# Attention scores: two fp32r products on the whole array, or plain fp32 products on its two 64-row halves

## The chip, the cores and the metric

The kernel runs on the eight cores of one Trainium2 chip. Each core computes one of eight sequences on its own; the cores exchange nothing. The time is the device time of the slowest core in microseconds. A profile is one execution, seen on its slowest core. Its span runs from that core's first instruction to its last.

## The reference

For each sequence of 256 tokens with 128 features there are four stages, and each adds its result to x: multi-query attention "a" with 16 heads of 64, an expert layer, a causal attention "b", and the same expert layer again. The change lies within attention a alone:

```python
kv = x @ Wkv;  k, v = kv[..., :64], kv[..., 64:]     # one key and value head for all 16 query heads
q  = layer_norm(x) @ Wq                              # 16 heads of 64
k, v = concat(null_k, k), concat(null_v, v)          # 2 null keys ahead: 258 keys
q, k = l2norm(q) * q_scale, l2norm(k) * k_scale
sim  = q @ k.T * 8                                   # masked: causal, but the first 64 are free
out  = softmax(sim) @ v;  out = out @ Wout
```

## The kernel before, in words

**Units of work.** The 16 heads are 8 pairs and 4 quads. The 258 keys are three blocks of 128, 128 and 2. The first 254 queries are called MAIN and the last two are the ends. The scores are computed with keys on partitions, in 13 jobs (`JOBS`). For each quad there are two "wide" jobs, one for each pair, with key block 0 against 254 queries of two heads. One "late" job follows, with key block 1 against 128 queries of four heads. A last job, "ends", takes the last two queries of all heads against all three key blocks.

**From a projection to scores.** TensorE projects a quad of queries (`project_queries`, two matmuls on 256 columns). ScalarE squares it (`query_square`) and VectorE sums it (`query_sums`, `query_squares`). GpSimd takes the power -0.5 (`query_norms`) and VectorE scales (`queries_scaled`). TensorE then transposes it with four matmuls (`transpose_queries`), into the PSUM bank `tr` for even quads and `yb` for odd ones. After this the 64 features of the even head of a pair lie on partitions 0 to 63, and those of the odd head on 64 to 127. ScalarE rounds each half to fp32r into `q2` (`query_rounded`, two copies of 64 partitions). VectorE writes what the rounding left, the rest, on the other 64 partitions (`query_rests`, two subtractions). The transposed keys, which stand twice, once on each half of the partitions, are rounded and their rest is taken in the same way (`key_rounded`, `key_rests`). A product `k_hi` times `q2` over 128 rows is thus k_hi(q_hi + q_rest), and one with `k_lo` is added to it. A job is two such matmuls of 508 or 512 columns into one bank of PSUM. Five banks serve in turn (`JOB_BANKS`).

**From scores to heads.** ScalarE takes the exponential of a job (`exps`) and GpSimd sets the masked part to zero (`mask`). TensorE weighs the values (`weigh`, `weigh_ends`). In `weigh` each product is split into two column halves of the array (`halves`), each with 64 stationary columns. VectorE divides by the sums (`heads_normed`), TensorE transposes (`transpose_heads`), VectorE copies (`heads_take`), and TensorE projects out (`project_out`).

**What sets the order.** Every engine works through its own list, which is written out by hand, and waits on semaphores. TensorE's list is: transposes of quad 0 and of the keys, projection of quad 3, four idle matmuls (`spin`), scores of quad 0, transposes of quad 1, weigh 0, scores of quad 1, transposes of quads 2 and 3, weigh 1, scores of quad 2, transposes of heads 0, scores of quad 3, ends, weigh 2, transposes of heads 1, weigh the ends, gate sums, and weigh 3 (with the transposes of heads 2 and of the ends in its middle). The projections out follow, with the transposes of heads 3 behind the first of them. GpSimd's list is: norms of quads 0, 1 and 2 with the key norms between, the masks of the first three jobs, norms of quad 3, and then the other masks.

Of the kernel before, what the change touches and what calls it, by code (L numbers as in the profile page):

```python
# [66 lines left out]
JOB_BANKS = [1, 0, 4, 1, 0, 2, 3, 1, 0, 2, 3, 1, 0]  # L67
# [21 lines left out]
def hybrid_layer(nc, x_in, head_in, kvw_in, wq_in, wout_in, late_in, half_in, sdn_in, out):  # L89
    ctx = ExitStack()  # L90
    with ctx:
# [6 lines left out]
        def sem(name):  # L98
# [17 lines left out]
        s_kT_psum, s_k_hi, s_k_lo = sem("kT_psum"), sem("k_hi"), sem("k_lo")  # L116
        s_q_psum, s_qsq, s_ss_raw, s_ss, s_rn, s_qn, s_qT_psum, s_q_hi, s_q_lo = [
            sem(n) for n in ("q_psum", "qsq", "ss_raw", "ss", "rn", "qn", "qT_psum", "q_hi", "q_lo")]
# [81 lines left out]
        k_hi = sb("k_hi", [P, BLOCKS, P], F32R)  # L200
        k_lo = sb("k_lo", [P, BLOCKS, P], F32R)
# [5 lines left out]
        q2 = sb("q2", [P, PAIRS, 2, SEQ], F32R)  # L207
# [5 lines left out]
        rd_ends = sb("rd_ends", [P, 2])  # L213
        on_ends = sb("on_ends", [P, 2, DH])
# [34 lines left out]
        ring = [bank(f"ring{i}") for i in range(RING)]  # L249
# [3 lines left out]
        ends_out = yb[0:PAIRS * ENDS, 0:2 * VW].rearrange("p (s v) -> p s v", s=2)  # L253
# [3 lines left out]
        job_banks = ring + [tr]  # L257
        y_banks = [(yb[:, 0:P], ring[3][:, 0:P])] + [(tr[:, 0:P], yb[:, 0:P])] * 3
        unit_banks = [two[:, 0], two[:, 1], ring[3][:], ring[2][:], ring[1][:], ring[0][:]]
        shared_banks = [ring[1][:, 0:SEQ], ring[0][:, 0:SEQ]]  # L260
        q_banks = [two[:, 0], two[:, 1], ring[2][:], ring[3][:]]
# [126 lines left out]
        def _(dve):  # L388
# [54 lines left out]
            def key_vars():  # L443

                dve.wait_ge(s_var_psum, 1)
                dve.wait_ge(s_ld_kvw, 16)
                tt(key_var[:], yb[:, 0:BLOCKS], field(kvw, KVW_AT, "key_eps"), ALU.add).then_inc(s_key_var, 1)
                dve.wait_ge(s_key_var, 1)
                ts(key_floor[:], key_var[:], L2_FLOOR2, None, ALU.mult).then_inc(s_key_floor, 1)
# [50 lines left out]
            def query_rests(g):  # L500
                src = (tr, yb)[g % 2][:].rearrange("p (j q) -> p j q", j=2)
                for s in range(2):
                    dve.wait_ge(s_q_hi, 2 * g + s + 1)
                    own, other = slice(s * DH, s * DH + DH), slice(DH - s * DH, 2 * DH - s * DH)
                    last = tt(q2[other, 2 * g:2 * g + 2, s, :], src[own], q2[own, 2 * g:2 * g + 2, s, :].bitcast(F32), ALU.subtract)  # L505
                last.then_inc(s_q_lo, 1)

            def key_rests():
                dve.wait_ge(s_k_hi, 1)
                dve.wait_ge(s_qk_scale, 1)  # L510
                nc.vector.scalar_tensor_tensor(k_lo[:], ring[0][:, 0:3 * P].rearrange("p (b k) -> p b k", b=BLOCKS), qk_scale[:],  # L511
                                               k_hi[:].bitcast(F32), op0=ALU.mult, op1=ALU.subtract).then_inc(s_k_lo, 1)

# [8 lines left out]
            def heads_take(g):  # L522
                dve.wait_ge(s_oT_psum, g + 1)
                nc.vector.tensor_copy(oT[:, 2 * g:2 * g + 2, 0:MAIN],  # L524
                                      tr[:, 0:2 * MAIN].rearrange("p (j q) -> p j q", j=2)).then_inc(s_oT, 1)

            def ends_normed():
                n = PAIRS * ENDS
                dve.wait_ge(s_pv_ends, 1)
                nc.vector.reciprocal(rd_ends[0:n], ends_out[:, :, DH]).then_inc(s_rd_ends, 1)  # L530
                dve.wait_ge(s_rd_ends, 1)
                tt(on_ends[0:n], ends_out[:, :, 0:DH], rd_ends[0:n].unsqueeze(2).to_broadcast([n, 2, DH]), ALU.mult).then_inc(s_on_ends, 1)

            def ends_take():
                dve.wait_ge(s_oT_ends_psum, 1)
                nc.vector.tensor_copy(oT[:, :, MAIN:], ring[3][:, 0:PAIRS * ENDS].rearrange("p (c q) -> p c q", q=ENDS)).then_inc(s_oT_ends, 1)
# [36 lines left out]
            ts(gate_sums[:], ring[2][:, 0:EXPERTS], 0.5, None, ALU.mult).then_inc(s_gate_sums, 1)  # L573
# [9 lines left out]
            def experts(n, order=range(TILES)):  # L583
# [38 lines left out]
                for k in range(RING):  # L622
                    g = ring[k][:].rearrange("p (e q) -> p e q", e=2)
# [111 lines left out]
        def _(act):  # L735
# [22 lines left out]
            def query_rounded(g):  # L758
                act.wait_ge(s_qT_psum, g + 1)
                src = (tr, yb)[g % 2][:].rearrange("p (j q) -> p j q", j=2)  # L760
# [4 lines left out]
            def key_rounded():  # L765
                act.wait_ge(s_kT_psum, 1)
                act.wait_ge(s_qk_scale, 1)
                activate(k_hi[:], ring[0][:, 0:3 * P].rearrange("p (b k) -> p b k", b=BLOCKS), ACT.Copy, scale=qk_scale[:]).then_inc(s_k_hi, 1)

            def exps(j):  # L770
                job, src = JOBS[j], job_banks[JOB_BANKS[j]]
                act.wait_ge(s_sim, j + 1)
                if job[0] == "wide":
                    activate(p0[:, job[1]], src[:, 0:2 * MAIN].rearrange("p (s q) -> p s q", s=2), ACT.Exp,  # L774
                             bias=shift[:]).then_inc(s_exp, 1)
                elif job[0] == "late":
                    activate(p1[:, 2 * job[1]:2 * job[1] + 2].rearrange("p c s q -> p (c s q)"), src[:], ACT.Exp, bias=shift[:]).then_inc(s_exp, 1)
                else:
                    n = HEADS * ENDS
                    activate(p_ends[:, 0:2].rearrange("p b s c q -> p (b s c q)"), src[:, 0:2 * n], ACT.Exp, bias=shift[:])  # L780
                    activate(p_ends[0:ENDS, 2].rearrange("p s c q -> p (s c q)"), src[0:ENDS, 2 * n:3 * n], ACT.Exp,
# [41 lines left out]
            UP_BANKS = [two[:, 0], two[:, 1], ring[1][:], ring[2][:], two[:, 0], two[:, 1]]  # L823
# [42 lines left out]
        def _(pe):  # L866
# [32 lines left out]
            def transpose_queries(g):  # L899
                pe.wait_ge(s_qn, g + 1)  # L900
                if g >= 2:
                    pe.wait_ge(s_q_lo, g - 1)
                if g == 2:
                    pe.wait_ge(s_exp, JOB_BANKS.index(4) + 1)
                for j in range(2):
                    for t in range(TILES):
                        at = j * SEQ + t * P
                        last = nc.tensor.transpose((tr, yb)[g % 2][:, at:at + P], qn[:, g, t, j * P:(j + 1) * P], ident)  # L908
                last.then_inc(s_qT_psum, 1)

            both_parts = ((k_hi, s_k_hi), (k_lo, s_k_lo))

            def sims(j):
                job, dst = JOBS[j], job_banks[JOB_BANKS[j]]
                before = [i for i in range(j) if JOB_BANKS[i] == JOB_BANKS[j]]
                if before:
                    pe.wait_ge(s_exp, before[-1] + 1)
# [431 lines left out]
```

## Time and profile before

| what | value |
|---|---|
| median of 3 runs (lowest, highest) | 72.6 us (72.55, 72.9) |
| the profiled execution's own time | 72.81 us |
| its span, slowest core | 71.1 us |
| spans of the eight cores | 70.1 to 71.1 us |
| mean granted TensorE clock of that core | 0.994 |

The profiled execution took 72.81 us in all, so 1.7 us lie around the span. It is 0.2 us above the median. Times in rows are microseconds from the start of the span. A matmul's recorded duration runs from its dispatch to its modelled end, so matmuls of one stream overlap, and the distance between their starts is the rate. "PEld" is the weight load. `128*64` after the names is the stationary operand (rows by columns), and `128x65 f32` is the moving operand. A merged row ("x4") runs from the first start to the last end.

### The profile page before, as it was taken

Reading aid. Unit: us, or ns where it says so; the run is one execution under the profiler, and the core shown is the slowest. Engines: PE = TensorE matmul, PEld = TensorE weight load, DVE = VectorE, ACT = ScalarE, POOL = GpSimd, SP = SyncE. Lnnn points to the kernel's source line nnn. Section 1 sums busy time; section 2 is a strip of 40 time slices with the busy share of each in tenths; the row PEclk is TensorE's granted clock in tenths of the full one; section 3 lists DMA queues with packets and bytes.
Section 4 is the critical chain, followed back from the end, with each engine's and each line's share of the span. In section 5 each row is a group of like instructions: output and inputs, shape, how many; then the busy total and the mean of one; then the engine's idle time right before and its main releaser. Section 6 shows DMA issues by size and latency. Waiting matters only on the chain.

```text
span 71.1 us, 1598 instructions; the slowest of 8 cores (70.1 to 71.1 us)
## 1 busy us (share of the span) xinstructions
PE 61.5 (86%) x593; PEld 48.8 (69%) x593; DVE 44.6 (63%) x148; ACT 32.5 (46%) x80; POOL 25.1 (35%) x55
## 2 busy tenths in 40 slices
PE   3995799969997979999999998999968999899720
PEld 2453698856676867896899965877946866677410
DVE  0060578499669499919463179699572456879930
ACT  0700325875963998983000034288301371467800
POOL 5300329799593903970000037600040000529300
PEclk9999999999999999999999999999999999999997
DMA  0738049999612344100000000000000000000002
GB/s 0 97 89 281 15 125 288 222 119 187 139 40 53 90 90 97 37 17 0 9 0 0 0 0 5 5 0 9 0 0 0 0 0 0 0 0 0 9 0 74
DMA packets 3384, 3.73 MB, mean 52 GB/s; under 512 B 432, under 2 KB 2736, under 8 KB 3376
## 3 DMA queue, kind: packets, MB, share of 16 engines
q1 hardware_dynamic: 2800, 2.50, 13.8%
q0 software_dynamic: 144, 0.85, 7.7%
q10 hardware_dynamic: 432, 0.27, 1.4%
q8 instruction: 5, 0.08, 0.5%
q14 instruction: 3, 0.02, 0.1%
HBM read 4.34 MB, written 0.13 MB: 63 GB/s over the span
## 4 chain that ended last, share of the span: by engine, by line
PE 65%; DMA 8%; ACT 8%; DVE 7%; issue 4%; POOL 2%; ACTq 1%; DVEq 0%
PE ring L868 24%; PE two L868 16%; PE yb L868 8%; DMA head<-in_head 8%; PE tr L868 5%; ACT hq L860 3%; PE tr L987 3%; PE ring L1114 3%; DVE q L505 2%; PE tr L908 1%; POOL rstd L301 1%; DVE hv L710 1%; ACT p L774 1%; DVE k_lo L511 1%; ACT q L763 1%
## 5 line engine op out<-in xcount | busy, mean ns | idle before, releaser
L868 PE MATMUL ring<-idle 128*128 128x256 bf16 x65 | 10.8, 305 | 1.4 <-DVE idle L420 1.1
L301 POOL TENSOR_TENSOR rstd<-ve,neghalf 128x2 f32<-128x2 f32 x3 | 2.1, 704 | 24.5 <-DVE ve L405 24.5
L868 PEld LDWEIGHTS ring<-idle 128*128 128x128 bf16 x65 | 6.8, 109 | 3.3 <-DVE idle L420 1.1
L315 POOL TENSOR_TENSOR rn<-ss,neghalf 128x8 f32<-128x8 f32 x4 | 6.6, 1646 | 1.8 <-DVE ss L492 1.8
L868 PE MATMUL two<-vals,p 128*64 128x65 f32 x192 | 6.9, 225 | 0.2 <-POOL p L326 0.2
L868 PEld LDWEIGHTS two<-vals,p 128*64 128x64 f32 x192 | 6.1, 137 | 0.8 <-issue 0.5
L774 ACT ACTIVATE p<-ring,shift 128x508 f32<-128x508 f32 x8 | 5.1, 683 | 2.9 <-PE ring L868 2.8
L326 POOL TENSOR_SCALAR_AFFINE_SELECT p<-p 128x128 f32<-128x128 f32 (+1 forms) x16 | 4.4, 297 | 5.1 <-ACT p L774 5.0
L868 PE MATMUL ring<-q,k_hi 128*128 128x508 f32 (+3 forms) x14 | 5.2, 381 | 1.0 <-issue 1.0
L868 PE MATMUL ring<-q,k_lo 128*128 128x508 f32 (+3 forms) x14 | 4.9, 372 | 0.1
L802 ACT COPY x_sb<-ring 128x128 f32<-128x128 f32 x1 | 0.3, 266 | 8.2 <-PE ring L868 8.2
L524 DVE COPY oT<-tr 128x508 f32<-128x508 f32 x4 | 2.7, 681 | 2.0 <-PE tr L987 2.0
L868 PEld LDWEIGHTS ring<-q,k_hi 128*128 128x128 f32 (+1 forms) x14 | 2.5, 181 | 1.6 <-issue 1.2
L505 DVE TENSOR_TENSOR q<-yb,q 64x512 fp32r<-64x512 f32 x4 | 2.8, 688 | 1.3 <-ACT q L763 1.3
L505 DVE TENSOR_TENSOR q<-tr,q 64x512 fp32r<-64x512 f32 x4 | 2.8, 688 | 1.0 <-ACT q L763 0.9
L868 PE MATMUL two<-wq,xgT 128*128 128x256 f32 x8 | 2.2, 392 | 1.2 <-ACT xgT L745 1.2
L519 DVE TENSOR_TENSOR on<-two,rd 128x256 f32<-128x256 f32 x8 | 3.0, 419 | 0.1
L868 PE MATMUL ring<-wout,oT 128*128 128x128 f32 x16 | 3.1, 275 | 0.0
L868 PE MATMUL yb<-wout,oT 128*128 128x128 f32 x16 | 3.1, 275 | 0.0
L483 DVE TENSOR_REDUCE ss<-qsq 128x8 f32<-128x512 f32 x3 | 2.1, 684 | 1.6 <-ACT qsq L756 1.6
L868 PEld LDWEIGHTS ring<-q,k_lo 128*128 128x128 f32 (+1 forms) x14 | 2.5, 181 | 0.8 <-DVE k_lo L511 0.4
L821 ACT ACTIVATE hr<-two 128x512 bf16<-128x512 f32 x4 | 2.3, 596 | 1.5 <-PE two L868 1.4
(234 smaller groups left out, 156.6 us busy)
## 6 DMA issues: line engine op xcount, KB each, us to landing
half<-in_half POOLq DMA_DIRECT2D x1, 832.0 KB, 11.7
wq<-in_wq SPq DMA_DIRECT2D x2, 256.0 KB, 5.8
wout<-in_wout SPq DMA_DIRECT2D x1, 512.0 KB, 7.0
wdn_wide<-in_half SPq DMA_DIRECT2D x8, 64.0 KB, 2.3
late<-in_late SPq DMA_DIRECT2D x1, 396.0 KB, 5.1
wdn_wide<-in_half SPq DMA_DIRECT2D x8, 24.0 KB, 2.2
kvw<-in_kvw ACTq DMA_DIRECT2D x1, 129.5 KB, 6.2
sdn<-in_sdn SPq DMA_DIRECT2D x1, 128.0 KB, 6.9
```

Of the source, the lines that this page charges most:

```text
L301: nc.gpsimd.tensor_tensor(rstd[:], ve[:], neghalf[:, 0:TILES], ALU.pow).then_inc(s_rstd, 1)
L315: nc.gpsimd.tensor_tensor(rn[:, g].rearrange("p t h -> p (t h)"), ss[:, g, 1].rearrange("p t h -> p (t h)"), neghalf[:], ALU.pow).then_inc ...
L326: last = nc.gpsimd.affine_select(out=part, in_=part, compare_op=ALU.is_ge, fill=0.0, base=base, pattern=[[0, 2], [step, n]], channel_multi ...
L505: last = tt(q2[other, 2 * g:2 * g + 2, s, :], src[own], q2[own, 2 * g:2 * g + 2, s, :].bitcast(F32), ALU.subtract)
L519: last = tt(on[:, g, t], heads_out[:, t, :, 0:DH], rd[:, g, t].unsqueeze(2).to_broadcast([P, 4, DH]), ALU.mult)
L524: nc.vector.tensor_copy(oT[:, 2 * g:2 * g + 2, 0:MAIN], tr[:, 0:2 * MAIN].rearrange("p (j q) -> p j q", j=2)).then_inc(s_oT, 1)
L774: activate(p0[:, job[1]], src[:, 0:2 * MAIN].rearrange("p (s q) -> p s q", s=2), ACT.Exp, bias=shift[:]).then_inc(s_exp, 1)
L821: activate(hr[:, 2 * u - 2:2 * u, :], UP_BANKS[i].rearrange("p (a b) -> p a b", a=2), ACT.Relu).then_inc(s_relu, 1)
L860: activate(hq[:, BLOCK_UNITS[u][0]:BLOCK_UNITS[u][-1] + 1, :], hv[:, BLOCK_UNITS[u][0]:BLOCK_UNITS[u][-1] + 1, :], ACT.Square).then_inc(s_ ...
L868: return nc.tensor.matmul(out_, lhsT, rhs, start=start, stop=stop, skip_group_check=True)
L987: last = nc.tensor.transpose(tr[:, at:at + n], src, ident[0:n, 0:n])
L1114: last = nc.tensor.transpose((ring[k] if e != 1 else ring[3])[:, at:at + P], gate_w[:, t, e:e + 1].to_broadcast([P, P]), ident)
```

## The change

Queries and keys are no longer rounded. One ScalarE copy per quad takes the transposed queries to `qT` (`queries_turned`), and one takes the keys to `kT` (`keys_turned`). VectorE's rests are gone. A job is now one fp32 product for each head of a pair, over 64 rows of the array: head s uses partitions 64s to 64s+63 of `kT` and `qT` and its own bank. Four banks are paired into two buffers of two banks (`score_banks`). Job j uses buffer j % 2, so it waits for the exponential of job j-2. The projections of quads 2 and 3 share the bank `yb`, and the queries are always transposed in `tr`. The ends are weighed in one product per key block with 32 stationary columns, and their heads come back in two copies. The order on TensorE is different: each quad's scores have the next quad's transposes ahead of the late job, the projection of quad 3 lies behind the scores of quad 0, weigh g stands behind the scores of quad g+1, and the ends job stands behind weigh 2.

```diff
-            def query_rounded(g):
+            def queries_turned(g):
                 act.wait_ge(s_qT_psum, g + 1)
-                src = (tr, yb)[g % 2][:].rearrange("p (j q) -> p j q", j=2)
-                for s in range(2):
-                    own = slice(s * DH, s * DH + DH)
-                    nc.scalar.copy(q2[own, 2 * g:2 * g + 2, s, :], src[own]).then_inc(s_q_hi, 1)
+                nc.scalar.copy(qT[:, 2 * g:2 * g + 2, :], tr[:].rearrange("p (j q) -> p j q", j=2)).then_inc(s_qT, 1)
...
             query_squares(2)
-            query_rests(0)
-            key_rests()
             queries_scaled(1)
             values()
+            queries_scaled(2)
             query_sums(3)
             query_squares(3)
-            query_rests(1)
-            queries_scaled(2)
             queries_scaled(3)
             heads_normed(0)
-            query_rests(2)
-            query_rests(3)
...
-            query_rounded(0)
-            key_rounded()
-            query_square(QUADS - 1)
-            act.wait_ge(s_shift, 1)
-            for j in range(3):
-                exps(j)
-            query_rounded(1)
-            for j in range(3, 6):
-                exps(j)
-            query_rounded(2)
-            query_rounded(3)
-            for j in range(6, len(JOBS)):
+            queries_turned(0)
+            keys_turned()
+            act.wait_ge(s_shift, 1)
+            exps(0)
+            exps(1)
+            queries_turned(1)
+            exps(2)
+            query_square(QUADS - 1)
+            exps(3)
+            exps(4)
+            queries_turned(2)
+            exps(5)
+            exps(6)
+            exps(7)
+            queries_turned(3)
+            for j in range(8, len(JOBS)):
                 exps(j)
...
+                job, dst = JOBS[j], score_banks[j % 2]
+                pe.wait_ge(s_kT, 1)
+                if j >= 2:
+                    pe.wait_ge(s_exp, j - 1)
+                pe.wait_ge(s_qT, QUADS if job[0] == "ends" else job[1] + 1 if job[0] == "late" else job[1] // 2 + 1)
+                for s in range(2):
+                    rows = slice(s * DH, s * DH + DH)
+                    if job[0] == "wide":
+                        last = mm(dst[:, s, 0:MAIN], kT[rows, 0, :], qT[rows, job[1], 0:MAIN])
+                    elif job[0] == "late":
+                        last = mm(dst[:, s, 0:2 * P], kT[rows, 1, :], qT[rows, 2 * job[1]:2 * job[1] + 2, KEYS0:MAIN])
+                    else:
+                        n = PAIRS * ENDS
+                        for b in range(BLOCKS):
+                            keys = P if b < 2 else ENDS
+                            last = mm(dst[0:keys, s, b * n:(b + 1) * n], kT[rows, b, 0:keys], qT[rows, :, MAIN:])
                 last.then_inc(s_sim, 1)
...
             def weigh_ends():
+                pe.wait_ge(s_qT, QUADS)
                 pe.wait_ge(s_mask, JOBS.index(("ends",)) + 1)
-                n = PAIRS * ENDS
-                for s in range(2):
-                    for b in range(BLOCKS):
-                        keys = P if b < 2 else ENDS
-                        last = mm(ends_out[:, s], p_ends[0:keys, b, s].rearrange("p c q -> p (c q)"), vals[0:keys, b],
-                                  b == 0, b == BLOCKS - 1)
+                for b in range(BLOCKS):
+                    keys = P if b < 2 else ENDS
+                    last = mm(ends_out, p_ends[0:keys, b].rearrange("p s c q -> p (s c q)"), vals[0:keys, b], b == 0, b == BLOCKS - 1)
...
             transpose_keys()
+            spin(SPINS_SIMS, ring[1])
+
+            def sims_of(g, between=lambda: None):
+                sims(JOBS.index(("wide", 2 * g)))
+                sims(JOBS.index(("wide", 2 * g + 1)))
+                between()
+                sims(JOBS.index(("late", g)))
+
+            sims_of(0, between=lambda: transpose_queries(1))
+            pe.wait_ge(s_qn, QUADS - 1)
             project_queries(3)
-            spin(SPINS_SIMS, ring[1])
...
-            sims_of(0)
-            transpose_queries(1)
+            sims_of(1, between=lambda: transpose_queries(2))
             weigh(0)
-            sims_of(1)
-            transpose_queries(2)
-            transpose_queries(3)
+            sims_of(2, between=lambda: transpose_queries(3))
             weigh(1)
-            sims_of(2)
             transpose_heads(0)
             sims_of(3)
+            weigh(2)
             sims(JOBS.index(("ends",)))
-            weigh(2)
             transpose_heads(1)
             weigh_ends()
```

## Rows read from the trace of the kernel before

**Rows 1.** The page's busy times: us, share of the span, instructions.

```profile
PE 61.5 (86%) x593; PEld 48.8 (69%) x593; DVE 44.6 (63%) x148; ACT 32.5 (46%) x80; POOL 25.1 (35%) x55
```

**Rows 2.** Chain in order of time: start us, us, what.

```profile
16.61 0.63 DVE k_lo L511
...
19.34 1.82 PE two L868 x48
21.17 0.54 issue
...
25.78 0.48 issue
```

**Rows 3.** Windows: us, busy of each engine, granted clock, DMA share, GB/s.

```profile
26.30:40.60 14.30, 14.30 (x181) 12.50 (x182) 8.16 (x22) 5.64 (x10) 3.73 (x11) 1.00 0.09 22
```

**Rows 4.** Timeline, 14 to 25 us: start us, us, engine, line, instruction.

```profile
14.58 1.19 ACT L763 CAST q<-tr 64x512 fp32r<-64x512 f32 x2 [0.71 <-PE tr L908]
15.49 1.03 PE L868 MATMUL ring<-wq,xgT 128*128 128x256 f32 x4
15.79 0.58 ACT L768 ACTIVATE k_hi<-ring,qk_scale 128x384 fp32r<-128x384 f32 x1
16.71 0.48 PE L868 MATMUL ring<-q,k_hi 128*128 128x508 f32 x1
17.29 0.50 PE L868 MATMUL ring<-q,k_lo 128*128 128x508 f32 x1
17.63 0.40 PE L868 MATMUL ring<-q,k_hi 128*128 128x508 f32 x1
17.86 0.39 PE L868 MATMUL ring<-q,k_lo 128*128 128x508 f32 x1
17.89 1.26 ACT L774 ACTIVATE p<-ring,shift 128x508 f32<-128x508 f32 x2 [0.73 <-PE ring L868]
19.04 0.69 ACT L777 ACTIVATE p<-tr,shift 128x512 f32<-128x512 f32 x1
...
20.21 1.39 DVE L505 TENSOR_TENSOR q<-yb,q 64x512 fp32r<-64x512 f32 x2 [1.26 <-ACT q L763]
```

**Rows 5.** Timeline of TensorE: an fp32 projection, its first instruction, then all four.

```profile
12.21 0.38 PE L868 MATMUL ring<-wq,xgT 128*128 128x256 f32 x1
12.21 1.03 PE L868 MATMUL ring<-wq,xgT 128*128 128x256 f32 x4
```

**Rows 6.** Timeline of TensorE: transposes, then column halves, fp32 and bf16.

```profile
23.63 0.60 PE L908 MATMUL yb<-shift_ident,qn 128*128 128x128 f32 x4
24.16 0.28 PE L868 MATMUL two<-vals,p 128*64 128x65 f32 x2
24.16 1.62 PE L868 MATMUL two<-vals,p 128*64 128x65 f32 x48
46.90 0.41 PE L868 MATMUL ring<-xsT,half 128*64 128x256 bf16 x4
```

**Rows 7.** Timeline, 29 to 36 us: the ends, and weigh 3.

```profile
29.75 0.26 PE L868 MATMUL ring<-q,k_hi 128*128 128x32 f32 x1
29.86 0.26 PE L868 MATMUL ring<-q,k_lo 128*128 128x32 f32 x1
30.59 0.33 ACT L780 ACTIVATE p_ends<-ring,shift 128x64 f32<-128x64 f32 x1
31.37 0.31 POOL L334 TENSOR_SCALAR_AFFINE_SELECT p_ends<-p_ends 2x32 f32<-2x32 f32 x1
32.27 1.16 PE L868 MATMUL yb<-vals,p_ends 128*16 128x65 f32 x12
33.68 0.69 PE L868 MATMUL two<-vals,p 128*64 128x65 f32 x16
...
35.00 0.69 DVE L524 COPY oT<-tr 128x508 f32<-128x508 f32 x1 [1.05 <-PE tr L987]
35.60 0.16 DVE L536 COPY oT<-ring 128x16 f32<-128x16 f32 x1
```

More of the change, by code:

```diff
@@ L246, in hybrid_layer @@
         probT = sb("probT", [P, 3 * P])
-        ring = [bank(f"ring{i}") for i in range(RING)]
+        score_banks = [bank(f"scores{i}", (P, 2, 512)) for i in range(2)]
+        ring = [score_banks[i // 2][:, i % 2] for i in range(RING)]
         two = bank("two", (P, 2, 512))
@@ L766, in key_rounded, with keys_turned @@
+            def keys_turned():
                 act.wait_ge(s_kT_psum, 1)
                 act.wait_ge(s_qk_scale, 1)
[L768 removed]
+                activate(kT[:], ring[0][:, 0:3 * P].rearrange("p (b k) -> p b k", b=BLOCKS), ACT.Copy, scale=qk_scale[:]).then_inc(s_kT, 1)
             def exps(j):
[L771 removed]
+                job, src = JOBS[j], score_banks[j % 2]
@@ L821, in experts @@
                     activate(hr[:, 2 * u - 2:2 * u, :], UP_BANKS[i].rearrange("p (a b) -> p a b", a=2), ACT.Relu).then_inc(s_relu, 1)
-            UP_BANKS = [two[:, 0], two[:, 1], ring[1][:], ring[2][:], two[:, 0], two[:, 1]]
+            UP_BANKS = [two[:, 0], two[:, 1], ring[1], ring[2], two[:, 0], two[:, 1]]
             experts(0)
@@ L907, in transpose_queries @@
                         at = j * SEQ + t * P
-                        last = nc.tensor.transpose((tr, yb)[g % 2][:, at:at + P], qn[:, g, t, j * P:(j + 1) * P], ident)
+                        last = nc.tensor.transpose(tr[:, at:at + P], qn[:, g, t, j * P:(j + 1) * P], ident)
                 last.then_inc(s_qT_psum, 1)
-            both_parts = ((k_hi, s_k_hi), (k_lo, s_k_lo))
             def sims(j):
[L914 to L917, printed above, removed]
-                elif JOB_BANKS[j] in (2, 3):
-                    pe.wait_ge(s_qn, JOB_BANKS[j] + 1)
-                if job[0] == "wide":
-                    pe.wait_ge(s_q_lo, job[1] // 2 + 1)
-                    for keys, ready in both_parts:
-                        pe.wait_ge(ready, 1)
-                        last = mm(dst[:, 0:2 * MAIN], keys[:, 0, :], q2[:, job[1], :, 0:MAIN], keys is k_hi, keys is k_lo)
-                elif job[0] == "late":
-                    pe.wait_ge(s_q_lo, job[1] + 1)
-                    late_q = q2[:, 2 * job[1]:2 * job[1] + 2, :, KEYS0:MAIN].rearrange("p c s q -> p (c s) q")
-                    for keys, _ in both_parts:
-                        last = mm(dst[:], keys[:, 1, :], late_q, keys is k_hi, keys is k_lo)
-                else:
-                    pe.wait_ge(s_q_lo, QUADS)
-                    n = HEADS * ENDS
-                    for b in range(BLOCKS):
-                        rows = P if b < 2 else ENDS
-                        for keys, _ in both_parts:
-                            last = mm(dst[0:rows, b * n:(b + 1) * n], keys[:, b, 0:rows],
-                                      q2[:, :, :, MAIN:].rearrange("p c s q -> p s c q"), keys is k_hi, keys is k_lo)
@@ L998, in project_out @@
                     pe.wait_ge(s_ld_wout, 16)
-                    pe.wait_ge(s_oT_ends, 1)
+                    pe.wait_ge(s_oT_ends, 2)
+                    pe.wait_ge(s_exp, JOBS.index(("late", QUADS - 1)) + 1)
                     for t in range(TILES):
@@ L1063, in _ @@
             pe.wait_ge(s_consts, 4)
-            pe.wait_ge(s_exp, JOBS.index(("wide", 7)) + 1)
-            mm(ring[2][:, 0:EXPERTS], ones[:], lt("gate")).then_inc(s_gate_sums_psum, 1)
+            mm(ring[0][:, 0:EXPERTS], ones[:], lt("gate")).then_inc(s_gate_sums_psum, 1)
             def transpose_rest():
@@ L1115, in spread @@
                         last.then_inc(s_g_psum, 1)
-                banks = [two[:, 0], two[:, 1], ring[1][:], ring[2][:], two[:, 0], two[:, 1]]
+                banks = [two[:, 0], two[:, 1], ring[1], ring[2], two[:, 0], two[:, 1]]
                 def up(i):
```

111 lines of the change are left out of this document (47 added, 64 removed).

## The prediction

> **What bounds the kernel now.** I read the page's busy times first. TensorE is busy for 61.5 of 71.1 us, VectorE for 44.6, ScalarE for 32.5 [rows 1]. That makes TensorE a suspect and no more, so the chain in order of time came next [rows 2]. Up to 26.3 us the chain changes engine: the key rests on VectorE stand in it (0.63 us at 16.61), and TensorE sits idle twice for about half a microsecond (0.54 at 21.17, 0.48 at 25.78). The trace calls that "issue". In TensorE's list these are the scores of quads 1 and 2, which wait for VectorE's query rests: the rests that start at 20.21 end at 21.60, just ahead of 21.70 [rows 4]. From 26.3 us to the end of attention a, TensorE is busy for 14.30 of 14.30 us at a granted clock of 1.00, which is its 2.4 GHz level [rows 3]. So there are two regimes. Up to 26.3 us the rounding chain and TensorE share the bound; after it, every 0.1 us that TensorE gains or loses is 0.1 us of the kernel. The stages behind attention a are untouched apart from names of banks, so I compare when weigh 3 starts, 33.68 us [rows 7], and carry the difference to the end.
>
> **Prices.** A plain fp32 product of 256 columns is two instructions, dispatched 0.215 us apart: (1.03 - 0.38) / 3 [rows 5]. The last outlives its streaming by a tail of 0.38 - 0.215 = 0.17. An fp32r product of 508 columns is one instruction and 0.235 apart (17.63 to 17.86), so a job costs 0.47 now [rows 4].
>
> A job afterwards is two fp32 products of 254 or 256 columns, four instructions. If the halves of the array work side by side this is 2 x 0.215 = 0.43; one after the other it is 0.86. No row shows row halves. The nearest rows are column halves: weigh has 48 instructions of 65 fp32 columns in 1.62 - 0.17 us, 0.030 each, where 65 columns alone would need 0.215 x 65/256 = 0.055. The bf16 halves do four matmuls of 256 columns in 0.41 us, and the first two instructions of a weigh start within 0.01 us of one another [rows 6]. I take 0.43 and keep 0.86 as the other end.
>
> A change of the way in which the array is split costs time. The transposes ahead of weigh 1 stop streaming at 23.63 + 0.60 - 0.17 = 24.06 and weigh 1 starts at 24.16 [rows 6], 0.10 later, and then its first weights are not hidden; weight-bound matmuls of 128 columns stand 0.11 apart (29.75 to 29.86) [rows 7]. I take 0.15, with 0.10 and 0.21 as ends. For going between the whole array and two row halves no row exists, so its lower end is zero.
>
> The Trainium skill's page TensorEngine Tiling (Array Packing), section Tiling Modes, says that changing the tiling mode, and not just the tile, drains TensorE. By that rule every boundary below is charged, as I do; without it the sum would lose the part for row halves, and that is the first rival. The 0.10 us above agrees with it for column halves, and no run yet shows row halves.
>
> **What is gained, part by part.**
> Start: ScalarE's copy of quad 0 is one of about 0.59 instead of two (1.19 at 14.58), and the keys are ready at 15.79 + 0.58 = 16.37, so scores start at 16.43 instead of 16.71 [rows 4]: 0.28.
> Key rests: the second matmul came 0.58 behind the first (16.71, 17.29) where 0.235 was due [rows 4]: 0.34.
> Query rests: weigh 0 stops streaming at 19.34 + 1.82 - 0.17 = 20.99 and scores begin at 21.71; weigh 1 at 24.16 + 1.62 - 0.17 = 25.61, scores at 26.26 [rows 2, 6]. With about 0.06 of first weights each, 0.78 + 0.71 = 1.49 goes.
> Weigh 0 took 1.82 against 1.62 for weigh 1, a wait for masks [rows 2, 6]: 0.20.
> Twelve jobs at 0.43 instead of 0.47: 0.48.
> Ends weighed by 6 instructions instead of 12 (12 take 1.16 - 0.17 us, about 0.09 each [rows 7]): 0.54.
> Sum 3.33. VectorE also loses four pairs of 1.39 us of rests and the key rests; beyond the stalls named, this is off the path.
>
> **What is lost.**
> Projection of quad 3: it ran at 15.49, under the rounding of keys and queries [rows 4]. It now waits for quad 2 to be scaled (both use `yb`) and stands behind quad 0's scores with nothing beside it: 4 x 0.215 = 0.86. If it hid completely, this would be 0.
> Ends scores: 12 instructions instead of 6. Those with 128 weights stand 0.11 apart [rows 7]; I take eight of these and four short ones at 0.03, so 1.00 against 0.50: 0.50. If the halves load weights side by side it is nearly 0.
> Boundaries: the new order runs whole array, row halves, whole array within every quad. From the first scores to weigh 3, I count 17 on the path (transposes 1, late 0, projection 3, wide 2; transposes 2, late 1, weigh 0, wide 4; transposes 3, late 2, weigh 1, transposes of heads 0, wide 6, weigh 2, ends, gate, weigh 3). Before there are 7 beside those that the two stalls covered (weigh 0, 1, 2, transposes of heads 1, ends' weighing, gate, weigh 3). Ten more at 0.15: 1.50, between 0 and 2.1.
> Two buffers: job j waits for the exponential of job j-2. Between wide jobs and late job of quads 0 to 2 the transposes cover this. In quad 3 nothing does: late 3 waits for wide 6 to finish (0.43 + 0.17 = 0.60), the exponential (0.69 [rows 4]) and two handovers of 0.05, 1.40 in all, while the two wide jobs occupy TensorE for 0.86: 0.54. Weigh 2 and all behind it wait too.
> Ends behind weigh 2: now their exponentials and mask are hidden by weigh 2. Afterwards only the transposes of heads 1 stand between. From the end of streaming: tail 0.17, two exponentials of 0.46 together (30.59 to about 31.05), mask 0.31 [rows 7], three handovers 0.15, 1.09 in all. The cover is four transposes, 0.60 - 0.17 = 0.43 [rows 6]: 0.65. Queued behind this wait are the gate sums, weigh 3 and all projections.
> Sum 4.05.
>
> At nothing I cost three edits. Exponentials read two banks at the same number of elements (0.58 apart now, 1.26 for two [rows 4]). ScalarE has about 0.4 us to spare ahead of each job that needs its copy. Quad 3's norms on GpSimd now hold the masks of quad 1 until about 24.5 us, while weigh 1 comes at about 25.6. The ends' heads return in two copies of 0.16 behind one of 0.69 [rows 7], 1.0 us beside the second part of weigh 3, 32 x 0.030 = 0.97; uncovered, the first projection out would be up to 0.2 late.
>
> **Sum.** 4.05 - 3.33 = 0.7 us later at weigh 3. The profiled execution took 72.81 us in all, so it would take 73.5; the median of the runs is 0.2 lower, 72.6, which gives 73.3.
>
> **Rivals.**
> *Row halves need no drain (faster).* Nine of the 17 boundaries are between the whole array and row halves without a column split. If those are free, 9 x 0.15 = 1.35 goes: 72.6 + 0.7 - 1.35 = 71.95, and 71.5 if the ends' weights load side by side as well. It decides below about 0.07 us per boundary. For it: no row shows such a drain. Against it: the column split has 0.10 or more.
> *Halves overlap only from the second instruction.* The program order is first half a, b, then second half a, b. If the second half cannot start before b of the first is dispatched, every unbroken run of score jobs has a lead and a tail with one half idle, 0.215 for each. There are eight runs: +1.7, which gives 75.0. Against it: weigh has the same order, and its first two instructions start together [rows 6], though the records cannot tell which half they belong to. The Trainium skill, TensorE: Matmul & The Clock Gate, Part 3, says matmuls start and end in program order; by that rule this rival holds and the sum would be its 75.0.
> *Row halves run one after the other*, so the change does not do what it says: 12 x 0.43 = 5.2 more, less 0.4 since late 3 then hardly waits: 78.1. Against it are the column halves.
>
> **How the numbers follow.** The forecast has 0.42, with 72.6 to 74.0 as its own range (boundary cost 0.10 to 0.21, and the ends). Free row boundaries have 0.27, the lead and tail 0.2, no overlap 0.07, and 0.04 is left. The range is 71.6 to 75.2: about a tenth lies above it (no overlap and the edge of the lead and tail) and nearly as much below. 0.5% is 0.36 us, about what a measurement of this kernel can tell from no change. Faster takes the free boundaries and little else, 0.28; same takes the low end of the forecast and the edge of that rival, 0.16; slower has the rest, 0.56.
>
> **What would show it.** In the profile afterwards: four score instructions of a job over 0.43 us rather than 0.64 or 0.86; gaps of 0.15 between transposes and late jobs; the projection of quad 3 at about 18.5 us; a gap of 0.5 ahead of late 3 and 0.6 ahead of the ends' weighing; weigh 0 at about 21.8, weigh 1 at 25.6, weigh 2 at 29.7, weigh 3 at 34.4 us. Boundaries far from 0.15 or a job far from 0.43 would break the sum; the waits on quad 3 and on the ends hold in either case.

## The result, and the profile after

The changed kernel takes 3.6% longer. Its ratio to the kernel before is 1.036 (95% interval 1.029 to 1.042), which is 75.2 us against 72.6. Its four runs have a median of 76.05 us; the ratio leaves out the two slowest, 76.34 and 81.39 us, which lie over 1.5% above the fastest. The direction was as forecast, but the forecast size was 0.7 us and the measured one is 2.6.

The busy times of the page, to be held against [rows 1]:

```profile
PE 65.8 (89%) x617; PEld 51.2 (69%) x617; DVE 39.0 (53%) x140; ACT 30.3 (41%) x76; POOL 25.0 (34%) x55
```

VectorE lost 5.6 us and ScalarE 2.2, and TensorE gained 4.3 (this page is of core 4, where part of that is a lower clock). The spans and clocks of the cores say more. Before, the cores lay between 70.1 and 71.1 us, with no clock under 0.986.

```profile
core 0: 73.1 us, clock 0.970
core 1: 72.2 us, clock 1.000
core 2: 71.2 us, clock 0.997
core 3: 72.1 us, clock 1.000
core 4: 74.0 us, clock 0.954
core 5: 73.4 us, clock 0.970
core 6: 71.3 us, clock 0.996
core 7: 71.1 us, clock 0.989
```

Three cores have a lower clock, and they are the three slowest. So there are two costs, one on every core and one on some.

**The cost on every core.** Cores start at different times because their loads land at different times. I therefore measure each core from the dispatch of its first query projection. The eight cores then agree within about 0.15 us, apart from two whose start was 0.2 us late.

| from the first projection, us | before | after, cores 1, 2, 3, 7 |
|---|---|---|
| first scores | 9.13 | 8.74 |
| weigh 3 | 26.10 | 27.34 |
| first projection out (x added) | 28.55 | 29.88 |
| first idle matmul behind the projections out | 33.12 | 34.41 |

A core whose clock stays up is 1.3 us late at the end of attention a. TensorE on core 2, whose first projection starts at 6.44, from its timeline (left out are score and weigh rows of the same kind):

```profile
15.18 1.13 PE L852 MATMUL scores<-qT,kT 64*128 64x254 f32 x8 [0.23 <-ACT kT L747]
16.24 0.66 PE L892 MATMUL tr<-shift_ident,qn 128*128 128x128 f32 x4
16.83 0.70 PE L852 MATMUL scores<-qT,kT 64*128 64x256 f32 x4
17.46 1.13 PE L852 MATMUL yb<-wq,xgT 128*128 128x256 f32 x4
18.52 1.13 PE L852 MATMUL scores<-qT,kT 64*128 64x254 f32 x8
...
26.76 1.13 PE L852 MATMUL scores<-qT,kT 64*128 64x254 f32 x8
28.29 0.70 PE L852 MATMUL scores<-qT,kT 64*128 64x256 f32 x4 [0.40 <-issue]
28.93 1.62 PE L852 MATMUL two<-vals,p 128*64 128x65 f32 x48
30.48 1.42 PE L852 MATMUL scores<-qT,kT 64*128 64x16 f32 x12
31.82 0.66 PE L959 MATMUL yb<-shift_ident,on 126*128 126x126 f32 x4
32.92 0.61 PE L852 MATMUL tr<-vals,p_ends 128*32 128x65 f32 x6 [0.44 <-POOL p_ends L332]
33.47 0.39 PE L852 MATMUL scores<-late,ones 128*128 128x8 f32 x2
33.79 0.69 PE L852 MATMUL two<-vals,p 128*64 128x65 f32 x16
```

Eight score instructions, two jobs, take 1.13 us in one merged row. The tail is 0.38, so they are dispatched 0.107 us apart, half of the 0.215 of a whole-array product [rows 5]. The halves do work side by side. From the start of two jobs to the next dispatch it is 1.06 us (15.18 to 16.24), though, where 2 x 0.43 = 0.86 is streaming: 0.20 for the boundary. A late job occupies 0.63 (16.83 to 17.46), again 0.20 more than its 0.43. Other boundaries are cheaper. The transposes ahead of a late job occupy 0.59 (16.24 to 16.83), 0.16 more than their 0.43, and weigh 2 occupies 1.55 (28.93 to 30.48), 0.10 more than its 1.45. Both forecast waits are there. TensorE's records leave 0.40 free ahead of the late scores of quad 3 and 0.44 ahead of the ends' weighing. Counted as the forecast counts, from the end of streaming, they are 0.67 each (28.29 - 26.76 - 0.86, and 32.92 - 31.82 - 0.43). The twelve instructions of the ends' scores last 1.34 us up to the next dispatch (30.48 to 31.82).

**The cost on some cores.** Here is core 4, the slowest, in windows around the ends' weighing (us, busy time of PE, PEld, DVE, ACT and POOL, then the granted clock, the DMA share and GB/s):

```profile
32.50:33.00 0.50, 0.20 (x4) 0.24 (x4) 0.50 (x1) 0.50 (x1) 0.15 (x1) 1.00 0.00 0
33.00:33.25 0.25, 0.25 (x6) 0.16 (x3) 0.08 (x1) 0.25 (x1) 0.00 (x0) 0.82 0.00 0
33.25:33.50 0.25, 0.25 (x3) 0.07 (x2) 0.00 (x0) 0.25 (x1) 0.00 (x0) 0.50 0.00 0
36.50:37.00 0.50, 0.50 (x14) 0.50 (x14) 0.47 (x3) 0.00 (x0) 0.00 (x0) 0.50 0.00 0
```

The clock is 1.00 until just behind the wait. Then it is 0.50, which is the 1.2 GHz level of the two, for about 6.8 us, until 40.0. On cores 0 and 5 it falls later, 1.2 us behind the wait and within weigh 3, and stays at 0.50 for about 3.4 us. What ran in this stretch shows the price:

```profile
32.80 0.72 PE L852 MATMUL tr<-vals,p_ends 128*32 128x65 f32 x6 [0.44 <-POOL p_ends L332]
33.98 1.14 PE L852 MATMUL two<-vals,p 128*64 128x65 f32 x16
35.04 1.11 PE L959 MATMUL yb<-shift_ident,on 126*128 126x126 f32 x4
36.27 2.00 PE L852 MATMUL two<-vals,p 128*64 128x65 f32 x32
```

The same 16 instructions of weigh 3 took 0.69 us on core 2, and here they take 1.14. On core 4 the idle matmul behind the projections out comes at 37.20 us from the first projection instead of 34.41, so it lost 2.8. Cores 0 and 5 are 1.6 late (36.00 and 35.97); 0.2 of this is their late start and 1.4 the clock. The span of the slowest core is the kernel's time, so one falling core in eight is enough. The execution of 76.34 us, which the ratio leaves out, has mean clocks of 0.954 to 0.968 on four cores, where the two counted ones have 0.954 to 0.973 on three. It looks like more of the same, so the ratio is rather too low than too high.

### The profile page after: what moved, and what is told of

Read it like the earlier page. It is cut to its first block, busy times and chain, and to the rows that moved or that the text cites. A ratio compares the mean times of both kernels' runs of the same rounds, so it can differ in the third digit from the quotient of the medians.

```text
span 74.0 us, 1639 instructions; the slowest of 8 cores (71.1 to 74.0 us)
## 1 busy us (share of the span) xinstructions
PE 65.8 (89%) x617; PEld 51.2 (69%) x617; DVE 39.0 (53%) x140; ACT 30.3 (41%) x76; POOL 25.0 (34%) x55
## 4 chain that ended last, share of the span: by engine, by line
PE 71%; ACT 10%; DVE 6%; DMA 4%; issue 4%; POOL 1%; DVEq 0%
PE scores L852 32%; PE two L852 17%; PE tr L852 5%; PE yb L852 4%; DMA x_sb<-in_x 4%; ACT hq L844 3%; PE yb L959 3%; PE scores L1085 3%; PE tr L892 2%; ACT qsq L735 2%; PE scores L996 1%; POOL rstd L299 1%; DVE hv L692 1%; ACT qsq L738 1%; ACT kT L747 1%
## 5 line engine op out<-in xcount | busy, mean ns | idle before, releaser
L852 PE MATMUL scores<-idle 128*128 128x256 bf16 x76 | 12.2, 301 | 1.4 <-DVE idle L418 1.1
L852 PEld LDWEIGHTS scores<-idle 128*128 128x128 bf16 x76 | 7.9, 108 | 3.7 <-DVE idle L418 1.1
L852 PE MATMUL scores<-qT,kT 64*128 64x254 f32 (+3 forms) x60 | 8.7, 373 | 0.6 <-issue 0.4
L852 PEld LDWEIGHTS scores<-qT,kT 64*128 64x128 f32 (+1 forms) x60 | 5.2, 178 | 2.7 <-issue 1.8
L753 ACT ACTIVATE p<-scores,shift 128x508 f32<-128x508 f32 x8 | 5.0, 681 | 4.5 <-PE scores L852 4.4
L508 DVE COPY oT<-yb 128x508 f32<-128x508 f32 x4 | 2.7, 686 | 4.9 <-PE yb L959 4.9
L852 PE MATMUL scores<-wout,oT 128*128 128x128 f32 x32 | 4.3, 291 | 0.0
L852 PEld LDWEIGHTS scores<-wout,oT 128*128 128x128 f32 x32 | 4.2, 211 | 0.0
L959 PE MATMUL yb<-shift_ident,on 126*128 126x126 f32 (+1 forms) x16 | 3.0, 320 | 0.0
L755 ACT ACTIVATE p<-scores,shift 128x512 f32<-128x512 f32 x4 | 2.8, 693 | 0.3 <-PE scores L852 0.3
```

What stands on the lines that cost most here:

```text
L508: nc.vector.tensor_copy(oT[:, 2 * g:2 * g + 2, 0:MAIN], yb[:, 0:2 * MAIN].rearrange("p (j q) -> p j q", j=2)).then_inc(s_oT, 1)
L753: activate(p0[:, job[1]], src[:, :, 0:MAIN], ACT.Exp, bias=shift[:]).then_inc(s_exp, 1)
L852: return nc.tensor.matmul(out_, lhsT, rhs, start=start, stop=stop, skip_group_check=True)
L959: last = nc.tensor.transpose(yb[:, at:at + n], src, ident[0:n, 0:n])
```

## The experiments

All distances are from the dispatch of a core's first query projection, on cores whose clock stays up. "Falls" counts the cores whose granted clock goes to 0.50 behind the ends, out of the eight of the profiled execution. "Low" counts the cores with a mean clock under 0.98 in all executions that the ratio rests on; a mean does not tell where the clock was low, but a core that falls behind the ends has 0.954 to 0.970 in these profiles.

| kernel | weigh 3 | idle matmul | falls | low | ratio to before (95%) |
|---|---|---|---|---|---|
| before | 26.10 | 33.12 | 0 | 0 of 48 | 1 |
| changed | 27.34 | 34.41 | 3 | 6 of 16 | 1.036 (1.029 to 1.042) |
| ends ahead of weigh 2 | 26.77 | 33.84 | 0 | 0 of 32 | 1.014 (1.005 to 1.023) |
| changed, wait filled | 27.40 | 34.47 | 0 | 1 of 24 | 1.024 (1.014 to 1.033) |
| before, ends behind weigh 2 | 26.71 | 33.73 | 2 | 4 of 24 | 1.015 (1.006 to 1.024) |
| projection 3 early | 26.93 | 34.00 | 4 | 11 of 24 | 1.039 (1.028 to 1.049) |
| heads 0 between | 26.87 | 33.94 | 3 | 3 of 8 | one run, 75.5 us |
| three edits together | 25.78 | 32.84 | 0 | 0 of 64 | 0.993 (0.989 to 0.997) |
| and whole-array ends | 25.34 | 32.41 | 0 | 0 of 88 | 0.992 (0.989 to 0.994) |

### Ends ahead of weigh 2

```diff
-            weigh(2)
             sims(JOBS.index(("ends",)))
+            weigh(2)
```

> The changed kernel with one edit: the ends' scores stand ahead of weigh 2 again, as before the change, so that weigh 2 hides their exponentials and mask. Marks are distances from the dispatch of the first query projection on the same core: weigh 3 at 26.10 before the change and 27.34 after it, the first idle matmul behind the last projection out at 33.12 and 34.41, on cores whose clock stays at 1.00. Theory (the wait ahead of the ends' weighing costs its own length and, on some cores, the clock: after it the granted clock fell to 0.50 on three of eight cores): weigh 3 at 26.7 to 26.8, no core falls to 0.50 behind the ends, slowest core 72.6 + 0.65 = 73.2 to 73.5 us. Rival (the clock falls because the scores occupy half of the array's rows at a time, wherever the wait is): weigh 3 gains the same 0.6, but two or three cores still fall, and the slowest core takes 74.5 us or more.

Weigh 3 came at 26.77 and no core fell. The order cost 0.57 us of schedule: 0.51 at the wait (the transposes of heads 1 now occupy 0.59 instead of 1.10), and most of the rest is a boundary less, since the ends' scores follow other row-half scores. TensorE goes from weigh 2 straight through (timeline of core 0):

```profile
27.99 1.97 PE L852 MATMUL scores<-qT,kT 64*128 64x256 f32 x16 [0.40 <-issue]
29.88 1.62 PE L852 MATMUL two<-vals,p 128*64 128x65 f32 x48
31.43 0.66 PE L959 MATMUL yb<-shift_ident,on 126*128 126x126 f32 x4
32.02 0.64 PE L852 MATMUL tr<-vals,p_ends 128*32 128x65 f32 x6
```

The row halves are all still there. The rival, which blames the clock on them, needed two or three falling cores, and there are none. The other wait of 0.40 us, ahead of the late scores of quad 3, is still there (the first row), and the clock of all eight cores stays at 1.00 over it. The kernel before has waits of 0.54 and 0.48 us as well [rows 2], and a clock of 1.00 on all eight cores from 17 to 30 us. So a short wait alone does not take the clock. The ratio of 1.014 is 73.6 us, a little above the expected 73.2 to 73.5. The marks give +0.7 us, 1.010, and lie inside the interval.

### The wait filled with idle matmuls

```diff
             transpose_heads(1)
+            pe.wait_ge(s_qT, QUADS)
+            spin(5, tr)
             weigh_ends()
```

> The changed kernel with five idle bf16 matmuls of 256 columns (0.107 us apart, 0.54 in all) between the transposes of heads 1 and the ends' weighing. They fill the 0.44 us in which TensorE is idle there and change no wait: weigh 3 should stay at 27.3 to 27.4 from the first projection. Theory (the idle stretch takes the clock): no core falls to 0.50, the slowest core takes 72.6 + 1.3 = 73.9 us. Rival (the light scores before it, or the row halves, take it): cores still fall as in the changed kernel, 75.2 us.

This run separates the length of the wait from the idleness in it. Weigh 3 stayed where it was (27.40, 0.06 later), the light scores and row halves ahead of it stayed too, and no core fell in the profiled execution. The timeline and one window of core 0:

```profile
32.66 0.66 PE L959 MATMUL yb<-shift_ident,on 126*128 126x126 f32 x4
33.15 0.71 PE L852 MATMUL tr<-idle 128*128 128x256 bf16 x5
33.79 0.64 PE L852 MATMUL tr<-vals,p_ends 128*32 128x65 f32 x6
```

```profile
34.00:36.00 2.00, 2.00 (x29) 1.54 (x26) 0.47 (x4) 0.49 (x1) 0.00 (x0) 1.00 0.04 8
```

Between the changed kernel and this one, at the same schedule, lie 1.036 and 1.024. The slowest core of the profiled execution has a span of 72.1 instead of 74.0 us. The filling does not remove the fall altogether. In another counted execution core 0 had a mean clock of 0.968 and the longest span, 73.0 us, and in one that is not counted two cores had 0.968. This is 1 of 24 cores (3 of 32 with the last) against 6 of 16 in the changed kernel, and it may be why the ratio is above the 1.018 that was expected. The light scores ahead of the gap may thus have a part in it; the idle stretch has the larger one.

### The kernel before with its ends behind weigh 2

```diff
-            sims(JOBS.index(("ends",)))
             weigh(2)
+            sims(JOBS.index(("ends",)))
```

> The kernel before the change with one edit: the ends' scores stand behind weigh 2, as after the change; products stay fp32r on the whole array. Theory (wait and clock come from the order, not from the products): weigh 3 moves from 26.10 to about 26.7, and some cores fall to 0.50 behind it, which gives 73.2 us where none falls and about 74.5 in runs where some do. Rival (the row halves take the clock): weigh 3 moves by the same 0.6 and no core falls, 73.2 us.

Weigh 3 moved from 26.10 to 26.71 and two cores fell, in a kernel without a row-half product in its scores. The wait is 0.47 us here. Core 2, timeline and windows:

```profile
31.96 1.16 PE L868 MATMUL yb<-vals,p_ends 128*16 128x65 f32 x12 [0.47 <-POOL p_ends L334]
33.05 0.39 PE L868 MATMUL ring<-late,ones 128*128 128x8 f32 x2
33.37 1.09 PE L868 MATMUL two<-vals,p 128*64 128x65 f32 x16
```

```profile
32.00:33.00 1.00, 1.00 (x12) 0.62 (x12) 0.21 (x1) 0.78 (x1) 0.00 (x0) 1.00 0.00 0
34.00:35.00 1.00, 1.00 (x13) 0.88 (x10) 0.00 (x0) 0.00 (x0) 0.00 (x0) 0.50 0.00 0
```

The clock's fall can thus be put into the old kernel by order alone, and taken out of the new one by order alone or, for the most part, by filling the gap. The fallen cores lost about 1.46 us at the idle matmul (35.18 and 35.09, against 33.73 and 33.62).

### The projection of quad 3 ahead of the scores

```diff
-        q_banks = [two[:, 0], two[:, 1], yb[:], yb[:]]
+        q_banks = [two[:, 0], two[:, 1], yb[:], two[:, 0]]
...
             transpose_keys()
-            spin(SPINS_SIMS, ring[1])
+            project_queries(3)
...
-            pe.wait_ge(s_qn, QUADS - 1)
-            project_queries(3)
```

Its square moves ahead on ScalarE, its sums on VectorE, and its norms on GpSimd (behind the first mask). Weigh 0 waits for quad 3 to be scaled.

> The changed kernel with the projection of quad 3 moved ahead of the scores, into the bank of quad 0, in place of the four idle matmuls, where TensorE waits for the keys' copy anyway; its square, sums and norms move ahead with it, and weigh 0 waits for quad 3 to be scaled. Theory (the projection in the path costs 0.86 and the boundary that it adds 0.2): weigh 0 moves from 14.35 to 13.3, weigh 3 from 27.34 to 26.3. The wait ahead of the ends stays, so some cores still fall: 74.2 us. Rival (the projection is covered by the wait for the first exponential and moving it gains nothing, or the norms on GpSimd hold weigh 0): weigh 3 stays within 0.3 of 27.34.

The gain is 0.41 instead of the expected 1.06, between theory and rival. The timeline of core 2 tells where the rest went:

```profile
15.09 1.03 PE L851 MATMUL two<-wq,xgT 128*128 128x256 f32 x4
16.05 1.13 PE L851 MATMUL scores<-qT,kT 64*128 64x254 f32 x8
17.11 0.66 PE L891 MATMUL tr<-shift_ident,qn 128*128 128x128 f32 x4
17.69 0.70 PE L851 MATMUL scores<-qT,kT 64*128 64x256 f32 x4
18.73 1.24 PE L851 MATMUL scores<-qT,kT 64*128 64x254 f32 x8 [0.34 <-ACT qT L741]
```

The scores of quad 1 now wait 0.34 us for ScalarE's copy of quad 1. In the changed kernel the projection stood over that copy. So the projection was in the path but covered a wait that nobody saw. From the late scores of quad 0 to those of quad 1 it is now 1.04 us, 0.41 more than the 0.63 of a late job, and the two jobs behind take 1.18 instead of 1.06 for a reason that was not looked into. Another 0.12 went at the start, where the projection is longer than the hole it fills (first scores at 8.86, not 8.74). This accounts for the 1.06 expected: 0.41 + 0.12 + 0.12 + 0.41 gained. The ends' wait stayed, and four cores fell. The ratio is 75.4 us where 74.2 was expected, so that the kernel as a whole is not shown to be faster than the changed one.

### The transposes of heads 0 inside quad 3's scores

```diff
-            transpose_heads(0)
-            sims_of(3)
+            sims_of(3, between=lambda: transpose_heads(0))
```

> The changed kernel with the transposes of heads 0 moved from ahead of quad 3's wide scores to between them and the late scores, where TensorE waits 0.4 us for an exponential. Theory (the two buffers cost a wait of 0.54 there, and a boundary costs 0.15 to 0.25): the wait goes, one boundary comes, and weigh 3 moves from 27.34 to about 27.0 from the first projection. Rival (the boundaries weigh as much as the wait): weigh 3 stays at 27.3. The ends' wait stays, so that some cores' clocks still fall.

Weigh 3 came at 26.87, a gain of 0.47: the wait of two buffers for an exponential was real, and TensorE can spend it on transposes. The gain is what the forecast's count gives, 0.67 of wait less one boundary of 0.20. Three cores fell, as they should with the ends' wait in place.

### Halves and boundaries by themselves

The tail behind the last addition, in short (`halves_job` is one product of 256 columns on each row half, `columns` one on each column half, `whole` two whole-array products of 128 columns):

```diff
+            halves_job(8)
+            whole(8)
+            halves_job(8, False)
+            whole(8)
+            columns(8)
...
+            for _ in range(6):
+                halves_job()
+                whole()
+            for _ in range(6):
+                columns()
+                whole()
```

> The changed kernel with a tail of products behind its last addition, which go to banks nobody reads: eight pairs of fp32 products of 256 columns on the two row halves, then whole-array products of 128 columns, then eight such products on one half alone, whole-array ones, eight pairs on the two column halves, whole-array ones, six times one pair of row halves and two whole-array products in turn, and six times one pair of column halves and two whole-array products in turn. Its whole time is of no interest. If the halves work side by side, eight pairs take 8 x 0.43 = 3.4 us and eight products on one half alone 8 x 0.43 as well; one after the other the pairs would take 6.9. A round of one pair and two whole products holds 0.43 + 0.43 us of streaming; the forecast's 0.15 for a boundary gives 1.16 a round for rows and for columns, free row boundaries 0.86, and 0.25 for a boundary (as the changed kernel's score runs suggest, 1.06 where 0.86 was due) about 1.3 for rows.

Timeline of TensorE on core 7; `x32` is both halves eight times, the following `x16` one half eight times:

```profile
72.31 3.72 PE L852 MATMUL scores<-qT,kT 64*128 64x256 f32 x32
75.96 2.05 PE L852 MATMUL yb<-qT,kT 128*128 128x128 f32 x16
77.94 3.72 PE L852 MATMUL scores<-qT,kT 64*128 64x256 f32 x16
...
89.16 0.70 PE L852 MATMUL scores<-qT,kT 64*128 64x256 f32 x4
89.79 0.71 PE L852 MATMUL yb<-qT,kT 128*128 128x128 f32 x4
90.44 0.70 PE L852 MATMUL scores<-qT,kT 64*128 64x256 f32 x4
...
96.81 0.65 PE L852 MATMUL two<-qT,kT 128*64 128x256 f32 x4
97.39 0.71 PE L852 MATMUL yb<-qT,kT 128*128 128x128 f32 x4
98.03 0.65 PE L852 MATMUL two<-qT,kT 128*64 128x256 f32 x4
```

Two halves take exactly as long as one, 3.72 us. The rival with no overlap is dead, and so is the one with a lead and a tail of 0.215 in every run: both halves' row would then be 0.215 longer than one half's. A round of one pair and two whole products takes 1.28 us for rows (89.16 to 90.44) and 1.22 for columns (96.81 to 98.03). Of this, 0.43 + 0.43 is streaming, which leaves 0.42 and 0.36 for two boundaries: 0.21 each for row halves and 0.18 for column halves with a 256-column product. Free row boundaries are dead as well. Of the expected rounds, 1.3 was nearest.

The Trainium skill's page TensorEngine Tiling (Array Packing), section Tiling Modes, says that a change of mode drains TensorE while tiles of one mode work independently. These rows agree with both halves of the rule: 3.72 us for one half and for two, and 0.21 us for a change. How much of the 0.21 is the drain and how much the first weights, they do not tell.

### Three edits together, and whole-array ends

> The changed kernel with three edits: ends' scores ahead of weigh 2, the projection of quad 3 ahead of the scores, and the transposes of heads 0 between wide and late scores of quad 3. If each brings what it brings alone (0.57, 0.41, about 0.35), weigh 3 comes at 26.0 from the first projection, level with 26.10 before the change, and no core's clock falls: 72.6 us, the same as before. If the later waits only move, it comes at 26.4 or later, 73.0 us.

These are the edits of the first, fourth and fifth experiment. Weigh 3 came at 25.78, 0.2 earlier than expected: 1.56 us gained where 0.57 + 0.41 + 0.47 = 1.45 were the single gains. No core fell, and the ratio to before is 0.993. Row halves in the mended order are thus no worse than the rounded products in theirs. Rounded products with the same edits were not run, so this does not say which of the two products is the better one.

The next kernel also puts the ends' scores on the whole array:

```diff
+            for s in range(2):
+                own = slice(s * DH, s * DH + DH)
+                nc.vector.tensor_copy(q_ends[own, s], qT[own, :, MAIN:]).then_inc(s_q_ends, 1)
...
+                        last = mm(dst[0:keys, 0, b * n:(b + 1) * n], kT[:, b, 0:keys], q_ends[:].rearrange("p s c q -> p (s c q)"))
```

> As the kernel with three edits, and the ends' scores as six whole-array instructions instead of twelve on row halves: the last two queries of the two heads of a pair are copied by VectorE beside zeros, so that one product over 128 rows gives both. The twelve instructions took 1.34 us until the next dispatch; six weight-bound ones should take 0.5 to 0.6 with the boundary. Weigh 3 then comes 0.7 to 0.8 earlier than with three edits alone, at 25.2 to 25.3, and the slowest core takes 71.8 us. If the copies on VectorE or a wait behind them eat it, there is no gain over the three edits.

> The kernel with three edits and whole-array ends once more, in more rounds. In its first profile weigh 3 came at 25.34 from the first projection where nothing had disturbed the start (26.10 before the change), but on four cores TensorE had been slowed ahead of the first scores, 0.6 to 1.7 us, which neither theory is about. If that is of the run and not of the kernel, the ratio to before is 0.985 to 0.995 (0.7 us of 72.6, less what the slowest core's start takes); if it comes from the kernel's own first microseconds (one more small fill on GpSimd), the same delay shows again on several cores and the ratio is 1.00 or above.

Weigh 3 came at 25.34 in both, 0.44 earlier than with three edits, where 0.7 to 0.8 was expected. The six instructions (timeline of core 4 in the first profile) occupy 0.71 us up to weigh 2, and not 0.5 to 0.6:.

```profile
30.16 0.78 PE L857 MATMUL scores<-q_ends,kT 128*128 128x32 f32 x6
30.87 1.62 PE L857 MATMUL two<-vals,p 128*64 128x65 f32 x48
```

The twelve that they replace occupy 1.15 us in the kernel with three edits, and not the 1.34 of the changed kernel; there they follow other row-half scores without a boundary.

In the first profile four cores had lost 0.6 to 1.7 us ahead of the transposes of quad 0; in the second one core had (0.96 us), and the ratio is 0.992. In its first profile that stretch had a low granted clock on core 3, before any edited TensorE instruction. Kernels without the added fill on GpSimd also show such a late start: core 0 of "heads 0 between" has its first scores at 9.49 instead of 8.74. Whether the fill makes it more frequent was not settled. Its interval (0.989 to 0.994) overlaps that of the three edits, so it is not shown to be better than they are. Both are faster than the kernel before by about 1% at most.

## Why the prediction was right in direction and wrong in size

The step that failed is the price of the wait for the ends. The forecast set it at 0.65 us, its own length, and had no term for the clock. It read 1.00 in [rows 3] and took it as given for the kernel afterwards. The length was right, 0.67 us by the same count. But on two to four cores of eight a stretch at half clock follows, which costs 1.3 to 2.9 us and sets the time of all. Of the 2.6 us, 1.3 is schedule by the marks, and the other 1.3 is what is left for the clock. The experiments bear this out only roughly. Moving the ends took 1.6 us off, of which 0.6 is schedule, and filling the gap took 0.9 off at the same schedule, so the clock's part is 0.9 to 1.3, within wide intervals. The other wait that the forecast put into this stage costs no clock: it stands in the kernel with the ends ahead of weigh 2, where no core fell.

Step by step, for the schedule (weigh 3 forecast 0.72 later, measured 1.24):

| step | forecast | shown |
|---|---|---|
| a job on two halves | 0.43 | 0.43, side by side |
| first scores earlier | 0.28 | 0.39 |
| boundary with row halves | 0.15 | out of them 0.20; into them 0.10 behind a weigh, 0.16 behind transposes, 0.20 behind the projection; 0.21 alone |
| ends' scores to the next dispatch | 1.00 | 1.34 |
| projection 3 in the path | 0.86 | in the path, but moving it gives back 0.41 |
| two buffers, late 3 | 0.54 | 0.67; 0.47 gained net by filling it |
| wait for the ends | 0.65 | 0.67; 0.57 gained by moving the ends |
| ends' weighing to the gate sums | 0.54, and 0.15 of boundary | 0.55 |
| copies of the ends' heads | 0 to 0.2, taken as 0 | about 0.09 at the first projection out (1.33 late, 1.24 at weigh 3); the cause was not tested |

Two terms missed most within the schedule. The first is the ends' scores, 0.34 too low. The list of 17 boundaries leaves out the one between them and the transposes of heads 1 (0.15 at its price), and the twelve instructions are 0.19 longer. The second is the boundary, sized from column halves as 0.10 seen, plus part of a weight load. The seven blocks of row halves and the projection of quad 3 cost 0.05 to 0.06 more each, 0.42 in all, and the three weighs 0.05 less each. The wait of the two buffers was 0.13 longer. The ends' weighing gave 0.14 back and the better start 0.11. Together this is 0.34 + 0.42 - 0.15 + 0.13 - 0.14 - 0.11 = 0.49, where the miss is 0.52. That the row halves would run side by side and that both waits would appear was right.

The rivals: free row boundaries (0.27) is refuted by 0.21 a boundary. Lead and tail (0.2), which gives 75.0 us, was nearest to the measured 75.2 but for a reason that is not there: two halves take as long as one. The Trainium skill, TensorE: Matmul & The Clock Gate, Part 3, says that matmuls start and end in program order; I drew from it that a second half must lag by one instruction. These runs do not show such a lag in the time. The range of 71.6 to 75.2 ends just where the ratio puts the time, which is luck: nothing in it stands for the clock, and the median of all four runs lies above it.

## What to carry to other kernels

A wait added to a stage can cost more than its length. The wait ahead of the ends' weighing, between light blocks, cost its length on every core and on some cores a stretch at half clock behind it, and the slowest core sets the time of all. The wait of 0.40 us between two blocks of scores was followed by no fall. So look at the granted clock core by core, and not on the slowest alone. Prefer an order in which the work behind a long handover (exponential, mask) is put ahead of a long block, and fill a gap that cannot be closed. Count the changes between ways of splitting the array, too. At 0.10 to 0.21 us each, the eleven additional ones cost, by estimate, about as much as the stalls of 1.8 us that the rounding had caused.

## What was not expected of the hardware

The clock fell to 0.50 behind a wait of only 0.44 us. On the changed kernel it did so on three of eight cores that ran the same instructions in the same distances from the first scores on (17.74 us to the ends' weighing, within 0.01 on all of them); for example core 5 (weigh 3 at 34.58 us) fell and core 1 (34.68) did not. The stretch ahead of the fall held light work as well, twelve products of 16 columns, four transposes and six products of 65 columns. A wait of 0.40 us between score blocks left the clock at 1.00 on all eight cores. Half a microsecond of idle bf16 matmuls in the gap kept all eight up in the profiled execution, and one core of 24 was low over the counted ones. Which cores fall differs from run to run with nothing in their schedules to tell them apart, so it stays open what decides it on a given core.
